# Whole transposes in windowed attention, evacuation by block, and spare matmuls in TensorE's pauses

**Profiler page.** How to read it: one execution, slowest core, us unless ns; L and a number is a source line. 1 busy time by engine, 2 the same in 40 slices (tenths; PEclk the granted TensorE clock), 3 DMA queues, 4 the chain that set the end, 5 groups by cost and what they waited for, 6 DMA issues and landing times. The chain is left out here.

```text
span 2019.7 us, 65788 instructions
## 1 busy us (share of the span) xinstructions
PE 1788.4 (89%) x25685; PEld 1211.7 (60%) x25685; DVE 1178.7 (58%) x2331; ACT 1065.5 (53%) x3473; POOL 912.7 (45%) x930
## 2 busy tenths in 40 slices
PE   5799999999999999679989888869797999999999
PEld 3665556555556555345555555538755767776776
DVE  5258888888888888326556555545454334433443
ACT  2468888888888888256656556511221112211121
POOL 0168888888888888354445444300001212211221
PEclk9869999999999999889999989989777999999999
DMA  4401000000000000146556555515003221122110
GB/s 166 149 17 29 29 25 28 28 24 28 29 25 27 28 28 20 44 133 163 152 155 168 137 152 146 136 33 101 22 1 76 55 54 46 38 57 49 46 38 16
DMA packets 165112, 136.01 MB, mean 67 GB/s; under 512 B 92143, under 2 KB 148437, under 8 KB 164872
## 3 DMA queue, kind: packets, MB, share of 16 engines
q1 hardware_dynamic: 159175, 127.58, 24.0%
q0 software_dynamic: 3840, 4.94, 0.9%
q10 hardware_dynamic: 1920, 1.03, 0.2%
HBM read 74.01 MB, written 40.71 MB: 57 GB/s over the span
## 5 line engine op out<-in xcount | busy, mean ns | idle before, releaser
L349 POOL TENSOR_TENSOR at_probs<-at_probs,at_rs 128x784 f32<-128x784 f32 x288 | 429.9, 1493 | 145.6 <-DVE at_rs L372 145.6
L441 ACT ACTIVATE at_probs<-at_sc,at_nmx 128x196 f32<-128x196 f32 x1152 | 482.3, 448 | 7.9 <-DVE at_nmx L367 7.9
L367 DVE TENSOR_REDUCE at_nmx<-at_sc 128x4 f32<-128x784 f32 x288 | 280.3, 974 | 80.8 <-PE at_sc L467 80.7
L467 PE MATMUL at_sc<-at_kw,at_qw 32*128 32x196 f32 x2304 | 277.1, 361 | 10.0 <-POOL at_qw L338 7.1
L2046 POOL TENSOR_TENSOR fc_spo<-fc_prod 64x256 f32<-64x256 f32 x144 | 104.3, 724 | 384.5 <-DVE fc_prod L2105 379.1
L441 ACT ACTIVATION_READ_ACCUMULATOR at_probs<-at_sc,at_nmx 128x1 f32 x1152 | 265.7, 231 | 0.0
L503 PE MATMUL at_ov<-at_pts,at_vs 98*32 98x256 f32 x2304 | 187.4, 396 | 62.1 <-ACT at_pts L433 42.2
L381 DVE COPY at_pts<-at_pt 98x512 f32<-98x512 f32 x288 | 195.6, 679 | 69.0 <-PE at_pt L487 59.6
L433 ACT COPY at_pts<-at_pt 98x512 f32<-98x512 f32 x288 | 173.8, 604 | 104.5 <-PE at_pt L487 99.4
L2188 PE MATMUL fc_qps<-fc_wk,fc_xs 99*128 99x128 f32 x1728 | 210.2, 279 | 16.8 <-DMA fc_xs<-fc_xp 16.8
L2188 PEld LDWEIGHTS fc_qps<-fc_wk,fc_xs 99*128 99x128 f32 x1728 | 202.5, 194 | 32.1 <-issue 28.8
(11 more groups left out here) (165 smaller groups left out, 2703.5 us busy)
## 6 DMA issues: line engine op xcount, KB each, us to landing
fc_xs<-fc_xp SPq DMA_DIRECT2D x140, 120.0 KB
at_vs<-attention_values SPq DMA_DIRECT2D x288, 49.0 KB
near_corners<-dn_split SPq DMA_DIRECT2D x24, 486.0 KB
dn_stack<-near_corners SPq DMA_DIRECT2D x24, 432.0 KB
dn_patch<-near_pixels SPq DMA_DIRECT2D x24, 384.0 KB
dn_patch<-near_pixels SPq DMA_DIRECT2D x48, 192.0 KB
dn_offs<-near_maps SPq DMA_DIRECT2D x24, 243.0 KB
attention_values<-ap_vrow SPq DMA_DIRECT2D x21, 256.0 KB, 2.4
```

Of the source, the lines that this page charges most:

```text
L349: nc.gpsimd.tensor_tensor(probs[s][p][:, :, :, :], probs[s][p][:, :, :, :], rs[s][:, 2 * p:2 * p + 2, :].unsqueeze(3).broadcast_to([P, 2, ...
L367: nc.vector.tensor_reduce(nmx[s][:, 2 * p:2 * p + 2, :], sc[p][:, :, 0:2 * NK].rearrange("p b (j k) -> p b j k", j=2), AX.X, ALU.max, nega ...
L441: nc.scalar.activation(probs[s][p][:, b, j, :], sc[p][:, b, NK * j:NK * j + NK], ACT.Exp, bias=nmx[s][:, 2 * p + b, j:j + 1], accum_out=su ...
L467: mm = nc.tensor.matmul(sc[p][:, b, NK * j:NK * j + NK], qw[s][r, 2 * j:2 * j + 2, :], kw[s][r, :], start=True, stop=True)
```

**Timings so far.**

| what | us |
|---|---|
| time, median of 3 runs | 2043.41 (2023.69 to 2055.67) |
| the profiled execution: time / span | 2021.59 / 2019.7 |
| mean granted TensorE clock, whole span | 0.946 |
| PE busy, whole span | 1788.4 (89%) |
| 400 to 600 us (attention): PE / ACT / DVE / POOL busy | 181.87 / 174.71 / 166.78 / 164.49 |
| one attention window at clock 1.00 (transposes begin at 140.44 and 145.35) | 4.91 |
| one attention window at clock 0.50 (transposes begin at 110.52 and 118.66) | 8.14 |
| pause of TensorE before the first scores (at 88.53) | 7.10 |
| granted clock rises to 1.00 in attention between | 134.92 and 136.80 |
| one reduction of maxima on DVE (L367), mean | 0.97 |
| one exponential on ACT (L441), mean / starts apart at 402.84, 403.25, 403.65 | 0.45 / 0.41, 0.40 |
| one copy of transposes, DVE L381 / ACT L433, mean | 0.68 / 0.60 |

**Reference program.**

```python
# x: (4, 32, 96, 96); BLOCK, HALO, HEADS = 8, 3, 4; WIN = 14, d = 8
q, k, v = split(einsum('bchw,oc->bohw', x, w_qkv), 3)
# 12 x 12 blocks per image; 64 queries see 14*14 = 196 keys, for each of 4 heads
k = concatenate([kh + rel_h, kw + rel_w], axis=-1)
sim = jnp.einsum('bid,bjd->bij', q, k)
attn = jax.nn.softmax(sim, axis=-1)
out = jnp.einsum('bij,bjd->bid', attn, v)
...
x = x + _L0_conv_ref(_gn(x), L0_conv_w_qkv, L0_conv_rel_h, L0_conv_rel_w)
x = x + _L1_conv_ref(_gn(x), ...)
x = x + _L2_conv_ref(_gn(x), ...)
x = x + _L3_conv_ref(_gn(x), ...)
```

**Modification.** Both pairs are transposed whole, 4 transposes for each image b into bank b % 2. VectorE copies images 0 and 2, ScalarE images 1 and 3, each as soon as its own bank is ready. The weighing of the values is one run of 16 matmuls instead of two of 8. ScalarE's and VectorE's orders change with it. And `keep_warm` adds matmuls of 512 columns that nobody reads: 5 at the end of the projections, 3, 3 and 2 ahead of attention steps -2, -1 and 0, 10 at the start of the Fourier stage, 10 ahead of its mode mixing, and 12 ahead of the last stage.

```diff
@@ -25,6 +25,12 @@
     else:
         with eng.If(eng.value_load(flag, min_val=0, max_val=1) > 0):
             yield
+
+
+def keep_warm(nc, bank, tile, n):
+
+    for _ in range(n):
+        nc.tensor.matmul(bank[:, 0:512], tile[:, 0:P], tile[:, 0:512], start=True, stop=True)
 
 
 def stage_norm(nc, name, x_sb, xpad, pad, far=None, x_dram=None, loads=(), zeroed=None, blocks=()):
@@ -160,6 +166,7 @@
             sem = lambda n: ctx.enter_context(nc.semaphore("ap_" + n))
             ps = [ctx.enter_context(nc.psum_tensor(f"ap_ps{i}", [P, 512], F)) for i in range(4)]
             vps = [ctx.enter_context(nc.psum_tensor(f"ap_vps{i}", [P, 512], F)) for i in range(2)]
+            spare = ctx.enter_context(nc.psum_tensor("ap_spare", [P, 512], F))
             vrow = [ctx.enter_context(nc.sbuf_tensor(f"ap_vrow{i}", [P, 4, P], F)) for i in range(VROWSETS)]
             qrow = [ctx.enter_context(nc.sbuf_tensor(f"ap_qrow{i}", [P, NROW, Q64], F)) for i in range(2)]
             keys_done, keys_out, queries_done, queries_out = sem("keys_done"), sem("keys_out"), sem("queries_done"), sem("queries_out")
@@ -256,6 +263,7 @@
                         o = g * VGROUP + a * P
                         mm = nc.tensor.matmul(vps[g % 2][:, P * a:P * a + P], pixels[:, o:o + P], wbd[:, 2, :], start=True, stop=True)
                     mm.then_inc(values_done, 1)
+                keep_warm(nc, spare, x_sb, 5)
 
         with ExitStack() as ctx:
             sem = lambda n: ctx.enter_context(nc.semaphore("at_" + n))
@@ -268,7 +276,7 @@
             sums = [sbc(f"sums{i}", [P, B, 2]) for i in range(2)]
             rs = [sbc(f"rs{i}", [P, B, 2]) for i in range(2)]
             probs = [[sbc(f"probs{i}_{p}", [P, 2, 2, NK]) for p in range(2)] for i in range(2)]
-            pts = [[sbc(f"pts{i}_{p}", [HK, 2, 2, 2, 2, Q64]) for p in range(2)] for i in range(2)]
+            pts = [[sbc(f"pts{i}_{b}", [HK, 2, 2, P]) for b in range(B)] for i in range(2)]
             sc = [ctx.enter_context(nc.psum_tensor(f"at_sc{p}", [P, 2, 512], F)) for p in range(2)]
             pt = [ctx.enter_context(nc.psum_tensor(f"at_pt{i}", [P, 512], F)) for i in range(2)]
             ov = [ctx.enter_context(nc.psum_tensor(f"at_ov{i}", [P, 512], F)) for i in range(2)]
@@ -371,14 +379,11 @@
                     wait(dve, exp_done, w, 4 * 2, 4 * p + 4)
                     nc.vector.reciprocal(rs[s][:, 2 * p:2 * p + 2, :], sums[s][:, 2 * p:2 * p + 2, :]).then_inc(inv_ready, 1)
 
-                def evac(w, p, s):
-                    wait(dve, pt_ready, w, 2, p + 1)
+                def evac(w, b, s):
+                    wait(dve, pt_ready, w, B, b + 1)
                     wait(dve, pv_done, w, 1, -1)
-                    if p == 0:
-                        part = pts[s][p][:, 0, :, :, :, :].rearrange("p c j h q -> p (c j h) q")
-                    else:
-                        part = pts[s][p][:, :, :, :, 0, :].rearrange("p b c j q -> p (b c j) q")
-                    nc.vector.tensor_copy(part, pt[0][0:HK, :].rearrange("p (n q) -> p n q", q=Q64)).then_inc(even_ready, 1)
+                    nc.vector.tensor_copy(pts[s][b][:, :, :, :],
+                                          pt[b % 2][0:HK, :].rearrange("p (c j q) -> p c j q", c=2, j=2)).then_inc(even_ready, 1)
 
                 def residual(w, gy, x, heads):
 
@@ -407,51 +412,44 @@
                         maxes(w + 2, 0, x % 2)
                     if there(w + 1):
                         inverse(w + 1, 1, (x + 1) % 2)
-                    if there(w):
-                        evac(w, 1, x % 2)
-                    if there(w + 2):
-                        maxes(w + 2, 1, x % 2)
                     if x % 2 == 0 and there(w + (-2)):
                         residual(w + (-2), gy, x - 2, (0, 1))
                     if x % 2 == 1 and there(w + (-3)):
                         residual(w + (-3), gy, x - 3, (2, 3))
+                    if there(w):
+                        evac(w, 2, x % 2)
                     if there(w + 2):
                         inverse(w + 2, 0, x % 2)
+                        maxes(w + 2, 1, x % 2)
                 rows(dve, step)
                 for h in range(2):
                     moments(NROW - 1, h)
 
             @block.scalar
             def _(act):
-                def evac(w, p, s):
-                    wait(act, pt_ready, w, 2, p + 1)
+                def evac(w, b, s):
+                    wait(act, pt_ready, w, B, b + 1)
                     wait(act, pv_done, w, 1, -1)
-                    if p == 0:
-                        part = pts[s][p][:, 1, :, :, :, :].rearrange("p c j h q -> p (c j h) q")
-                    else:
-                        part = pts[s][p][:, :, :, :, 1, :].rearrange("p b c j q -> p (b c j) q")
-                    nc.scalar.copy(part, pt[1][0:HK, :].rearrange("p (n q) -> p n q", q=Q64)).then_inc(odd_ready, 1)
-
-                def exps(w, p, s, part):
-                    if 0 in part:
-                        wait(act, max_ready, w, 2, p + 1)
-                        wait(act, pt_ready, w, 2, p + 1 - 2 * 2)
-                    for b in part:
+                    nc.scalar.copy(pts[s][b][:, :, :, :],
+                                   pt[b % 2][0:HK, :].rearrange("p (c j q) -> p c j q", c=2, j=2)).then_inc(odd_ready, 1)
+
+                def exps(w, p, s):
+                    wait(act, max_ready, w, 2, p + 1)
+                    wait(act, pt_ready, w, B, 2 * p + 2 - 2 * B)
+                    for b in range(2):
                         for j in range(2):
                             nc.scalar.activation(probs[s][p][:, b, j, :], sc[p][:, b, NK * j:NK * j + NK], ACT.Exp,
                                                  bias=nmx[s][:, 2 * p + b, j:j + 1], accum_out=sums[s][:, 2 * p + b, j:j + 1]).then_inc(exp_done, 1)
 
                 def step(w, gy, x):
                     if there(w + 1):
-                        exps(w + 1, 1, (x + 1) % 2, (0,))
-                    if there(w):
-                        evac(w, 0, x % 2)
-                    if there(w + 1):
-                        exps(w + 1, 1, (x + 1) % 2, (1,))
+                        exps(w + 1, 1, (x + 1) % 2)
                     if there(w):
                         evac(w, 1, x % 2)
                     if there(w + 2):
-                        exps(w + 2, 0, x % 2, (0, 1))
+                        exps(w + 2, 0, x % 2)
+                    if there(w):
+                        evac(w, 3, x % 2)
                 rows(act, step)
 
             @block.tensor
@@ -468,60 +466,46 @@
                                                   start=True, stop=True)
                     mm.then_inc(scores_ready, 1)
 
-                def may_transpose(w, p):
+                def transposed(w, b, s):
+                    p = b // 2
                     wait(pe, normed, w, 2, p + 1)
-                    wait(pe, even_ready, w, 2, p)
-                    wait(pe, odd_ready, w, 2, p)
-
-                def transposed(w, p, s):
-                    if p == 0:
-                        may_transpose(w, 0)
-                    for b in range(2):
-                        for c in range(2):
-                            for j in range(2):
-                                if p == 0:
-                                    o = P * (2 * c + j)
-                                    mm = nc.tensor.transpose(pt[b][0:HK, o:o + P], probs[s][p][:, b, j, HK * c:HK * c + HK], ident[:, :])
-                                for h in range(2 * p):
-                                    o, r = Q64 * (4 * b + 2 * c + j), slice(Q64 * h, Q64 * h + Q64)
-                                    mm = nc.tensor.transpose(pt[h][0:HK, o:o + Q64], probs[s][p][r, b, j, HK * c:HK * c + HK], ident[r, r])
+                    wait(pe, (even_ready, odd_ready)[b % 2], w, 2, p)
+                    for c in range(2):
+                        for j in range(2):
+                            o = (2 * c + j) * P
+                            mm = nc.tensor.transpose(pt[b % 2][0:HK, o:o + P], probs[s][p][:, b % 2, j, HK * c:HK * c + HK], ident[:, :])
                     mm.then_inc(pt_ready, 1)
 
-                def weigh(w, g, i, c, following):
+                def weigh(w, g, i):
 
                     s = i % 2
-                    if c == 0:
-                        wait(pe, v_loaded[s], g, 16 * VSRING, 32 * (i // 2 + 1))
-                        if i % 2 == 0:
-                            wait(pe, res_step, w, HEADS // 2, -HEADS)
-                        if following is not None:
-                            may_transpose(following, 1)
-                        else:
-                            wait(pe, even_ready, w, 2, 2)
-                            wait(pe, odd_ready, w, 2, 2)
-                    for b in range(B):
-                        mm = nc.tensor.matmul(ov[i // 2 % 2][C * b:C * b + C, :].rearrange("p (m n c) -> p m n c", n=2, c=BLK)[:, :, s, :], vs[i % VSRING][:, c, C * b:C * b + C],
```

(27 more changed lines are left out.)

**Predicted.** Attention at full clock was taken as nearly bound by TensorE, 4.91 us a window. Longer windows (+29), spare matmuls at attention (-17) and ahead of mixing and last stage (-5) sum to +7 us, 2050 us; range 2012 to 2084 us.

**Effect.** The kernel now needs 0.76% more time.

The change took 2032.67 us (median of 42 executions, 2016.00 to 2055.77); the kernel before took 2034.48 us (median of 42, 1998.93 to 2101.48). Over all executions the medians are level, and the mean is 6 us lower with the change (2034.2 against 2040.3). The ratio on record, 1.0076 with a 95% interval of 1.005 to 1.0101, compares only the executions within 1.5% of the fastest of their kernel, 37 of the 42 of the change and 14 of the 42 before: among these the change is 0.8% or some 15 us slower, within 2%. The profiled execution after took 2030.72 us, with a span of 2028.9 us and a mean granted clock of 0.966.

What follows compares the result with a forecast made beforehand.

Steps and rivals of the forecast that it cites:

- fit in the pauses, at no cost: All stages with spare matmuls: these run within TensorE's pauses and add no time of their own.
- no change at its start: Fourier stage's start: transfers set the pace, so nothing was counted for the spare matmuls there.
- -2 us at the mixing: Ahead of the mode mixing: clock starts low, 0.81 of 10 us; spare matmuls win back 2 us.
- the forecast of -3 us: Ahead of the last stage: clock starts low, 0.69 of 10 us; spare matmuls win back 3 us.
- the forecast was -17 us: Start of attention: spare matmuls keep the clock up, saving some 5.4 windows at 8.14 us instead of 4.91.
- the low stretch of one profile: Start of attention: clock at 0.50 until about 136 us with TensorE busy throughout, some 5.4 windows.
- +0.2 us each, +29 us in all: Attention: each window grows by about 0.2 us through a new loop; 144 x 0.2 = +29 us.
- the forecast's loop: Attention: image 1's transposes wait for ScalarE's copy of image 3, behind exponentials, maxima and scores; 5.04, about 5.1 us.
- the forecast of +7 us: Whole kernel: +29 - 17 - 5 = +7 us, 2050 us, within 2% (chance 0.78).

**Why the prediction came out as it did.**

**The main cause.** The change gains nothing, and is 0.8% or some 15 us slower where the quickest executions are compared, because the 20 spare calls (matmuls that nobody reads) of the Fourier stage run where the stage's real work should. TensorE's first real matmul came 22.9 us after the last one of the deformable stage, instead of 15.5, and the mixing 20.5 instead of 11.5 us after the matmul ahead of it: +16.4 us. The two profiled spans differ by 9.2 us in all (2019.7 and 2028.9), and by 17.2 us outside the deformable stage, which the change does not touch. With only these two sets of spare matmuls taken out of the change, the two gaps fell to 13.9 and 11.5 us. In the four profiled kernels that have them the gaps are 22.9 to 23.1 and 20.3 to 20.6 us, in the six profiles without them 13.9 to 15.5 and 11.3 to 11.5 us.

**The step that failed** is the one by which the spare matmuls "fit in the pauses, at no cost". For the Fourier stage the forecast was no change at its start and -2 us at the mixing; it measured +7.4 and +9.0 us. I took the idle times of 15.5 and 11.5 us for room, and did not ask where in them the spare matmuls could begin. At 1353.4 us GpSimd, ScalarE, TensorE and the first load of the Fourier stage all start together, after a wait at the boundary of the stages; the spare matmuls stand behind this boundary in TensorE's program too, so most of the pause was over before they could begin. What was left before the change was 4.15 us at the stage's start (1361.54 to 1365.69) and 2.2 us at the mixing; the spare matmuls took 12.8 us (1353.46 to 1366.23) and 11.3 us (1430.31 to 1441.59). A stretch at the higher clock has to be worth more than the matmuls that buy it, and the 2 us forecast for the mixing were not there to gain: its 512 matmuls took 29.3 us at a mean clock of 1.00 with the spare matmuls, and 29.3 us at 0.93 and 0.92 without them.

**Where the pause was real, they cost nothing or paid.** Ahead of the last stage, transfers set the start 14.7 us behind the boundary (1527.29 to 1541.94), and the spare matmuls took 12.2 us of that: the gap was 16.8 us before and after, and the stage ran 3.1 us shorter (483.5 against 486.6), as the forecast of -3 us had it. Ahead of attention the forecast was -17 us. With these spare matmuls alone added to the kernel before, attention took 11.5 us less than in the first profile of the kernel before (744.2 to 732.7); added to the whole transposes they gave -7.1 us (751.4 without any spare matmul to 744.3). The clock between 110 and 120 us went from 0.50 to 1.00. The Trainium skill, page "TensorE: Matmul & The Clock Gate", Part 1 (the HAM clock gate), says that "the default state is throttled, and activity releases the throttle"; the trace agrees there with the second half. It does not agree everywhere: in the kernel before TensorE was busy in 40.50 of 40.50 us from 96.3 us on, and the clock stayed at 0.50 until 136.8. The sign was right and the size too large. The forecast took the low stretch of one profile for that of the kernel: it ended at 136.8 us there, but at 113.3 and 121.2 us in two more executions of the same kernel, and at 121.6 us with the whole transposes and no spare matmul. Counted from the end of the projections to the first transpose of the 31st window, the spare matmuls gave 11.4, 1.7 and 4.9 us against these three executions of the kernel before. And they cost something themselves: the first transpose came 3.1 us later with them (96.28 to 99.39).

**The windows.** Forecast was +0.2 us each, +29 us in all. Measured was 5.06 against 4.95 to 4.97 us, +0.09 to +0.11 us, 12 to 15 us over 138 windows at full clock. All of attention took only 7.2 us more with the transposes and orders alone (744.2 to 751.4), since the low stretch at its start was shorter in that execution; the kernel before has such short ones too, so no run shows that the transposes shorten it. The mechanism was right in kind, a loop through the other engines that closes around TensorE: TensorE is busy 99% of the time (197.80 of 200 us from 400 on) and still does not set the pace. Its own instructions would fit into 1.01 + 0.87 + 1.00 + 1.01 + 0.87 = 4.76 us. The loop that sets the pace was another one than forecast. The forecast had image 1's transposes wait for ScalarE's copy of image 3, 5.04 to 5.1 us; it runs through VectorE's reciprocals instead. All engines in one window of the change:

```profile
404.37 0.42 ACT L441 ACTIVATE at_probs<-at_sc,at_nmx 128x196 f32<-128x196 f32 x1 [0.75 <-DVE at_nmx L375]
...
405.98 0.60 ACT L433 COPY at_pts<-at_pt 98x512 f32<-98x512 f32 x1
...
406.44 0.46 ACT L441 ACTIVATE at_probs<-at_sc,at_nmx 128x196 f32<-128x196 f32 x1
...
408.05 0.64 ACT L433 COPY at_pts<-at_pt 98x512 f32<-98x512 f32 x1
...
408.25 0.18 DVE L380 RECIPROCAL at_rs<-at_sums 128x4 f32<-128x4 f32 x1 [0.45 <-ACT at_probs L441]
408.34 0.98 DVE L375 TENSOR_REDUCE at_nmx<-at_sc 128x4 f32<-128x784 f32 x1
...
409.43 0.42 ACT L441 ACTIVATE at_probs<-at_sc,at_nmx 128x196 f32<-128x196 f32 x1 [0.74 <-DVE at_nmx L375]
```

Eight exponentials with a copy among them (404.37 to some 408.1), the reciprocal of the probabilities' sums that waits for the last of them, the maxima behind it in VectorE's queue, and the next exponentials: 409.43 - 404.37 = 5.06 us. The diff had put the reciprocals of pair 0 ahead of the maxima of pair 1; before, they stood at the end of the step. With the maxima ahead of them again, and nothing else, a window took 4.97 us and attention 11.5 us less than in the change; with ScalarE's copies moved between the exponentials as well, 4.89 us and 25.6 us less. With the copies moved and the reciprocals left where the change puts them it took 5.56 us. So the forecast's loop, if it is the one that is left when the reciprocals are out of the way, is at most 4.97 us long.

**The total.** That the forecast of +7 us came near the measured one (+9.2 us between the profiles, level medians) is luck. A miss of 18 us in the Fourier stage (-2 forecast, +16.4 measured) was partly paid for by attention (+12 forecast as +29 and -17, +0.1 measured), where the windows cost about half of what I had set down, and in the two profiles by the untouched deformable stage, -8.0 us; the last stage gave the 3 us forecast, and the smaller stretches add 3.7 us. The deformable stage varies by itself: 502.9, 511.8 and 515.4 us in three executions of the kernel before, 494.3 to 517.8 us over ten profiles of all kernels. Why it does was not tried.

**What the forecast left out** is that the clock of the kernel before also falls in the middle of a stage, in some executions, and that the change varies less: 2016 to 2056 us against 1999 to 2101 us in 42 executions each. Two more executions of the kernel before, at 2093.74 and 2050.50 us, show where: stretches of attention at clock 0.50 in mid-stage (three in the first, one in the second), and 80.5 instead of 52.4 us in the first half of the Fourier stage. None of the six profiles with whole transposes has such a stretch in mid-attention, but of the four with halves two have none either; and none of the four with spare matmuls at the Fourier stage's start has the slow Fourier half, which three of the six without them have. So the spare matmuls that cost 7.4 us where the clock comes up by itself may save 28 us where it does not. With so few profiles this is a likely reading and not shown.

**What to carry to other kernels.**

Ask what ends a pause before filling it: spare work can only fill the part of a pause that lies behind its own place in the program, and it has to be over when the real work's input arrives. An engine that is busy 99% of the time need not set the pace, where waits hide within merged instructions; add up its own instructions and look for a loop through the others. In a pipeline of in-order engines, no instruction that waits for the slowest engine's last result should stand ahead of the one that this engine waits for next: swapping one reciprocal and one reduction was worth 11.5 us here, as much as attention's spare matmuls gave at best. And take more than one profile of a kernel whose time varies: what a low clock costs in one execution need not be there in the next.

**What the runs showed of the hardware.**

The granted clock can fall to 0.50 in a stretch in which TensorE had been busy 91% of the time at 1.00 (82.31 of 90 us ahead of the fall), and stay there for 44.4 us while TensorE is busy 100% of the time (40.00 of 40 us); a window of attention then takes 8.13 instead of 4.95 us. At the start of attention it came back to 1.00 at 136.8, 113.3 and 121.2 us in three executions of one kernel. It can also stay low through the first half of the Fourier stage, with TensorE busy all the time (10.00 of each 10 us), in some executions of a kernel and not in others; the same 192 matmuls and 96 transposes took 64.5 us busy (41.6 + 22.9) in one and 36.5 us (22.4 + 14.1) in another. What decides it, the runs do not show. The 512 matmuls of 128x32 of the mode mixing took 29.3 us in all ten profiles, at mean clocks of 0.90 to 1.00. A spare call of 512 float32 columns stands as two matmuls in the trace: the 5 calls after the projections are 10 matmuls and took 4.46 us at clock 1.00, 0.89 us a call.
